# Row halves of the next expert block made one block later, ahead of the weight copies, in the feed-forward stage

### What does this kernel compute?

```python
def _L0_ffn_ref(x, router_w, router_b, fc1_w, fc1_b, fc2_w, fc2_b):
    logits = jnp.einsum('btd,ed->bte', x, router_w) + router_b
    topk_val, topk_idx = jax.lax.top_k(logits, 2)
    weights = jax.nn.softmax(topk_val, axis=-1)
    cw = jnp.einsum('btk,btke->bte', weights, jax.nn.one_hot(topk_idx, 8))
    h = jnp.einsum('btd,efd->btef', x, fc1_w) + fc1_b      # d = 128, f = 512
    h1, h2 = jnp.split(h, 2, axis=-1)
    a = jax.nn.silu(h1) * h2
    y = jnp.einsum('bteh,edh->bted', a, fc2_w) + fc2_b
    return jnp.einsum('bted,bte->btd', y, cw)
```

### What was edited?

ScalarE makes the rounded half of block n + 1, not of block n + 2, right behind the gates of block n and ahead of the low weight copy. VectorE makes the remainder of block n + 1, not of block n + 2, right behind the gate products of block n and ahead of the high weight copy and of `give`. Ahead of the loop only block 0 is halved. TensorE's program, with its turns of rows two blocks ahead, is as before.

```diff
--- before.py
+++ after.py
@@ -730,10 +730,10 @@
                 for f in range(2):
                     nc.scalar.activation(gate[z][:, f], ps[:, H1[z], f * BLK:(f + 1) * BLK], ACT.Silu,
                                          bias=b1_now[j % WBUFS][:, f:f + 1]).then_inc(gate_ready, 1)
+                if not last:
+                    halve(n + 1, 1 - z)
                 if ahead:
                     weights(n + WBUFS - 1, (j + WBUFS - 1) % XBUFS, (experts >> (3 * j)) & (EXPERTS - 1))
-                if not last:
-                    halve(n + 2, z)
 
             def step(o, st, opening=False):
                 kind, i = st[0], st[1]
@@ -827,8 +827,7 @@
 
                 return act.value_load(table_p[0:1, bass.ds(i, 1)], min_val=0, max_val=EXPERTS ** XBUFS - 1)
 
-            for n in range(2):
-                halve(n, n)
+            halve(0, 0)
             for k in range(TOPK):
                 with act.Fori(k * PH // XBUFS, (k + 1) * PH // XBUFS - 1) as i:
                     experts = experts_of(i)
@@ -838,7 +837,7 @@
                     act.wait_ge(experts_ready, LEAD + TOPK)
                 experts = experts_of((k + 1) * PH // XBUFS - 1)
                 for j in range(XBUFS):
-                    block_of((k + 1) * PH - XBUFS + j, j, experts, last=(k == TOPK - 1 and j >= XBUFS - 2), ahead=(k < TOPK - 1 or j < XBUFS - WBUFS + 1))
+                    block_of((k + 1) * PH - XBUFS + j, j, experts, last=(k == TOPK - 1 and j == XBUFS - 1), ahead=(k < TOPK - 1 or j < XBUFS - WBUFS + 1))
 
 
         @block.vector
@@ -1183,14 +1182,14 @@
                 for j in range(XBUFS):
                     n = XBUFS * i + j
                     block_of(n, j)
+                    if not last or k < TOPK - 1 or j < XBUFS - 1:
+                        rest(n + 1, 1 - j % 2)
                     if not last or k < TOPK - 1 or j < XBUFS - WBUFS + 1:
                         high_part(j + WBUFS - 1, (experts >> (3 * j)) & (EXPERTS - 1))
                     if j > 0:
                         give(k, i, j - 1, apart)
                     elif not first:
                         give(k, before, XBUFS - 1)
-                    if not last or k < TOPK - 1 or j < XBUFS - 2:
-                        rest(n + 2, j % 2)
                 if apart:
                     dve.wait_ge(base_in[XBUFS - 1], LEAD + 16)
 
@@ -1198,8 +1197,7 @@
             dve.wait_ge(experts_ready, LEAD + 1)
             for j in range(WBUFS - 1):
                 high_part(j, dve.value_load(table_e[0:1, j:j + 1], min_val=0, max_val=EXPERTS - 1))
-            for n in range(2):
-                rest(n, n)
+            rest(0, 0)
             for k in range(TOPK):
                 turn(k, k * turns, None, first=True)
                 with dve.Fori(k * turns + 1, (k + 1) * turns - 1) as i:
```

### Where does the old version spend its time?

How to read it: one execution, slowest core, us unless ns; L and a number is a source line. 1 busy time by engine, 2 the same in 40 slices (tenths; PEclk the granted TensorE clock), 3 DMA queues, 4 the chain that set the end, 5 groups by cost and what they waited for, 6 DMA issues and landing times. The chain is left out here.

```text
span 1262.2 us, 47446 instructions
## 1 busy us (share of the span) xinstructions
PE 1169.9 (93%) x13916; PEld 1032.6 (82%) x13917; DVE 1010.5 (80%) x3837; ACT 997.2 (79%) x3496; POOL 885.2 (70%) x1214
## 2 busy tenths in 40 slices
PE   6888999999999999999999999738999998999996
PEld 4566778888888888888888887628999998999995
DVE  6558988888888888988988887756777775777774
ACT  2686899999999999999999998735666665666663
POOL 6336777777777777777777776766777775777775
PEclk9898999999999999999999999968999998999998
DMA  6142011111111111111111111114555554554552
GB/s 184 52 168 79 23 51 57 40 44 59 40 44 59 40 44 55 44 40 59 44 40 59 44 40 62 61 59 146 152 152 151 153 140 127 152 151 141 158 153 68
DMA packets 73347, 108.59 MB, mean 86 GB/s; under 512 B 15036, under 2 KB 39300, under 8 KB 73156
## 3 DMA queue, kind: packets, MB, share of 16 engines
q1 hardware_dynamic: 53444, 63.19, 18.1%
q0 software_dynamic: 19840, 44.62, 10.1%
HBM read 46.18 MB, written 53.18 MB: 79 GB/s over the span
## 5 line engine op out<-in xcount | busy, mean ns | idle before, releaser
L775 ACT ACTIVATE probs<-ps,neg_max 128x128 f32<-128x128 f32 (+1 forms) x1024 | 337.4, 360 | 5.8 <-DVE neg_max L963 4.8
L648 POOL DMA_INDIRECT xs<-normed,row x256 | 261.7, 1022 | 81.5 <-issue 78.1
L775 ACT ACTIVATION_READ_ACCUMULATOR probs<-ps,neg_max 128x1 f32 x1024 | 232.0, 227 | 0.0
L1153 DVE SCALAR_TENSOR_TENSOR probsT<-ps,b_now,masked 128x256 f32<-128x256 f32 x288 | 126.1, 479 | 84.8 <-PE ps L1249 66.9
L1247 PE MATMUL ps<-xT_hi,w_now 128*128 128x256 f32 x576 | 174.1, 302 | 6.0 <-DVE xT_lo L1134 5.9
L731 ACT ACTIVATE masked<-ps,b_now 128x256 f32<-128x256 f32 x288 | 120.7, 471 | 65.2 <-PE ps L1249 64.6
L1249 PE MATMUL ps<-xT_hi,w_now 128*128 128x256 f32 x576 | 163.8, 284 | 0.0
L1248 PE MATMUL ps<-xT_lo,w_now 128*128 128x256 f32 x576 | 162.9, 283 | 0.0
L1432 PE MATMUL ps<-w,probsT 128*128 x1152 | 152.2, 275 | 0.0
L587 POOL TENSOR_TENSOR probs<-probs,inv_sums 128x384 f32<-128x384 f32 x120 | 99.5, 829 | 72.9 <-DVE inv_sums L913 70.1
L1390 PEld LDWEIGHTS ps<-w_o,mixedT 128*128 128x128 f32 x1024 | 134.8, 194 | 16.3 <-issue 8.7
(11 more groups left out here) (244 smaller groups left out, 3174.1 us busy)
## 6 DMA issues: line engine op xcount, KB each, us to landing
v<-xs SPq DMA_DIRECT2D x102, 260.0 KB
kT<-xs SPq DMA_DIRECT2D x34, 260.0 KB
xs<-pad_rows SPq DMA_DIRECT2D x16, 520.0 KB, 3.2
normed<-h SPq DMA_DIRECT2D x32, 256.0 KB, 2.6
xs<-normed,row POOLq DMA_INDIRECT x256, 2.4
w_parts<-in_w SPq DMA_DIRECT2D x1, 2048.0 KB, 8.8
xs<-probs,v POOLq DMA_INDIRECT x108
out_h<-probs,v POOLq DMA_INDIRECT x108
```

The costliest lines, as they stand in the source:

```text
L648: pool.indirect_dma_start((xs[0], xs_parts)[k], bass.IndirectOffsetOnAxis(ap=row[par][:, k, j:j + 1].bitcast(U32), axis=0), normed2[par][: ...
L775: ins = nc.scalar.activation(probs_p[par][:, half, slots[n]], ps[:, SCORES + half, slots[n]], ACT.Exp, bias=neg_max[par][:, half, n:n + 1] ...
L1153: V.scalar_tensor_tensor(actT[z][:, f], ps[:, H2[z], f * BLK:(f + 1) * BLK], b1_now[j % WBUFS][:, 2 + f:3 + f], gate[z][:, f], ALU.add, AL ...
```

### What were the times without the change?

| | before |
|---|---|
| median of 3 runs | 1260.38 us (1259.52 to 1260.53) |
| profiled execution, its own time | 1264.33 us |
| its span in the trace | 1262.2 us |
| mean granted TensorE clock | 0.973 |
| busy TensorE (matmul) | 1169.9 us (93%) |
| busy VectorE | 1010.5 us (80%) |
| busy ScalarE | 997.2 us (79%) |
| busy GpSimd | 885.2 us (70%) |

### What did the forecast say?

TensorE was taken to set the pace at 2.65 us a block; the change closes a loop of about 3.16 us, 0.51 more, over 143 block edges 73 us: 1260.4 + 73 = 1333 us, range 1321 to 1346 us.

### Did it help?

The edit cost 5.7% of the run time.

| | before | after |
|---|---|---|
| median | 1260.85 us (1259.52 to 1265.74) | 1333.61 us (1331.42 to 1336.54) |
| ratio, 95% interval | | 1.0571 (1.0554 to 1.0589) |
| profiled execution, its own time | 1264.33 us | 1331.08 us |
| its span | 1262.2 us | 1329.0 us |
| mean granted TensorE clock | 0.973 | 0.975 |

The kernel became 72.8 us slower. The median before is here that of eight runs, the three of the table of before among them.

What follows compares the result with a forecast made beforehand.

Steps and rivals of the forecast that it cites:

- TensorE sets the pace before the change: Feed-forward stage: TensorE is busy 60.00 of 60 us at full granted clock; a block takes 2.65 us.
- The sum of the loop: Feed-forward block: first layer, products, remainder, next first layer; remainder ends at 3.04 to 3.12, period about 3.16 us.
- The allowance of 0.05 to 0.1 us for release and refilling: Between remainder and next head: estimated time for the release and the refilling of an idle TensorE, 0.05 to 0.1 us.
- The overlap of 0.08: VectorE, products to remainder: instructions perhaps overlap by 0.08 us, so the remainder ends at 3.04 to 3.12.
- 0.51 us for each of 143 block edges: Feed-forward stage: period of 3.16 us is 0.51 more than 2.65; over 143 block edges that is 73 us.
- the rounded half is ready in time: ScalarE: gates end at 1.86, plus 0.37 for the half makes 2.23, before VectorE is free.
- second layer and turned rows hide nothing: TensorE: both run inside the period but hide nothing of it, standing ahead of the wait in TensorE's order.
- The way to no loss: Feed-forward loop: earlier products close it 0.4 to 0.5 us sooner, inside 2.65; about 1260 us; within 0.2%: 0.02.
- The clock as a further loss: TensorE: a clock that falls because of the idle gaps would add to the loss; no size given.
- the loop theory: Feed-forward stage: next head needs VectorE's remainder behind this block's products, which need its first layer; that loop's length sets pace.

### Why was the prediction right?

The kernel took 1333.6 us, where 1333 were forecast. The main cause of the 72.8 us is a loop between two engines that the change closes. Before, the remainder of the rows that TensorE needs at the head of a block had been made during block n - 2, so it was ready early. After, it is made during the block just ahead, behind that block's gate products, which themselves need the first layer of that block. With VectorE's half of the change alone the kernel took 1333.3 us, like the whole change (1333.6). With the remainder put just ahead of the products, at the same one-block distance, it took 1267.9 us. These two runs show the cause.

- **That TensorE sets the pace before the change**, at 2.65 us a block with no gap: right. The mean interval of remainders from 940 to 1000 us is 2.65 before, and 437 matmuls are left in 60 us after, of 524.
- **The sum of the loop, about 3.16 us:** right in its parts. The products start 1.86 us after the head (1.83 was forecast from the trace before), the remainder starts 0.79 later, takes 0.41 and releases TensorE in 0.06: 3.12 us. The allowance of 0.05 to 0.1 us for release and refilling was a guess that no row of the trace before shows; the record after has 0.06. The overlap of 0.08, which the forecast left open, is there in full.
- **What the forecast did not see:** two of eight intervals are longer, 3.23 and 3.31 to 3.37 us, at the turn of the program's loop, so the mean inside that loop is 3.17. Before, the products are late there too (2.11 and 1.91 us after the head in place of 1.83), but a long interval between remainders (2.92) was made up for by two short ones (2.52 each), and TensorE's heads stayed 2.65 us apart, as the remainder had a block of slack; with the loop closed nothing makes up for it. After, the first of the two blocks has its head 0.08 us and its products another 0.16 us later than other blocks. What in the program's turn delays them was not tested. Nor did the forecast see that blocks written out outside the loop take only 3.01 us.
- **How near the number came** is partly luck. 0.51 us for each of 143 block edges was forecast; from the first remainder to the last the profiled executions differ by 71.3 us, which is 0.50 each. The sum of one block (3.16 for 3.12), the turns of the loop, which make it longer, and the blocks outside the loop, which make it shorter, nearly cancel.
- **That the rounded half is ready in time:** right. With ScalarE left as before, the time is the same.
- **That second layer and turned rows hide nothing:** right. They stand ahead of the wait in TensorE's order and were inside the 2.65 us already; in the block shown they end by the record 0.18 us before the next head.
- **The way to no loss, that the products start earlier once TensorE idles:** they did not; in the blocks compared they start 0.03 us later after the head than before.
- **The clock as a further loss:** it did not fall. The granted clock was 1.00 in both kernels away from the change of choice, in stretches of 60 us.
- **That the new place ahead of the copies brings nothing against before:** it follows from the loop theory and was measured. The new places at the old distance of two blocks took 1263.5 us, ratio 1.0025 (1.0009 to 1.0042). The places matter only once the distance is one block: then, with the old places, the kernel took 1453.2 us, 192 us more than before.

The profiled executions differ by 66.8 us and the medians by 72.8. From the first remainder to the last the profiled executions differ by 71.3; but the first remainder itself, ahead of which lies the attention stage that the change does not touch, came at 858.2 us in the profile before and at 855.0 in the one after (854.1 to 860.2 in those of the experiments), and the time behind the last remainder is 1.3 us shorter.

### What carries over to other kernels?

When a hand-over is moved one iteration closer to its consumer, add up the whole round from the pace-setting engine back to itself: if the sum is under that engine's own period, the move is nearly free (with the remainder ahead of the products, 2.63 us by the sum against 2.65 cost 7 us here); if it is over, the difference is paid in every iteration (with the remainder behind the products, 3.12 against 2.65 cost 73 us; behind the weight copy and the scaling too, 3.99 cost 192). Within such a loop the order of two neighbours on the helping engine decided here: what the pace-setting engine needs next goes first, what it needs later goes behind. And slack of one iteration also absorbs unevenness, such as that at a loop's turn, which no sum of median durations shows.

### What did the runs show of the hardware?

- **A short idle gap in every block did not lower TensorE's clock.** With 0.41 us of idle ahead of the head's weight load in a block of 3.12 us, and in the kernel with the remainder behind copy and scaling even with 1.27 us in one of 3.99, the granted clock stayed at 1.00, the 2.4 GHz level, from 1180 to 1240 us. The Trainium skill ("TensorE: Matmul & The Clock Gate", "A second HAM failure mode: psum-queue depth-cycling") tells of a kernel whose clock went up and down with frequent short idle times between groups of matmuls; in these runs that did not happen. The clock did fall in the stretch that holds the change of choice with its wait for data: 0.94 from 1060 to 1120 us, before as after. In the kernel after, TensorE stood still for 4.22 us there, up to 1096.68, and from 1095 to 1100 us the granted clock was 0.50, the 1.2 GHz level.
- **The releaser that a wait names is the last one by the records.** Before, most waits of the products are put down to TensorE; after, most are put down to ScalarE's gates (126.4 us of idle against 33.0 for TensorE). Yet the products start 0.03 us later in the block than before. In the block shown the gates begin at 1203.75 and the first takes 0.47, so it ends at 1204.22, and TensorE's last matmul ends at 1204.45, nearer to the products' start at 1204.60. Which of the two holds the products was not tested; the sum does not depend on it.
